# Turning the expert loop of a graph and mixture-of-experts kernel by half a block

### What is the reference?

```python
hg = jnp.einsum('nh,eih->nei', xf, Wg)
hu = jnp.einsum('nh,eih->nei', xf, Wu)
act = jax.nn.silu(hg) * hu
y = jnp.einsum('nei,ne,ehi->nh', act, cw, Wd)
shared = jax.nn.silu(xf @ Ws_g.T) * (xf @ Ws_u.T) @ Ws_d.T
y = y + shared
return (x + y.reshape(b, s, h)).astype(hidden_states.dtype)
```

### What was edited?

TensorE's order within a block becomes: gate/up half 1 of block j, the first two of its four down pieces, gate/up half 0 of block j+1, the last two down pieces. The first half 0 runs ahead of the loop. The transposes of the activations move to the middle of gate/up matmuls, and the turn of the next block's rows goes into half 1. The block's y is copied out of PSUM a block later, after the next sigmoid. All twelve remainders are made on VectorE, GpSimd makes none. The last expert is written out separately: its refills are the shared down weights, one step of the shared down product stands among its down pieces, and one gather less is done.

```diff
-            split(e, POOL_LO[0]) ... split(e, POOL_LO[1])
...
+            def second_half(e, j, x_ahead):
+                for c in range(C):
+                    if c % 2 == 0:
+                        wait_piece(pe, e, 4 + c // 2)
+                    gate_up(1, c)
+                    if c == 1 and x_ahead:
+                        x_turn(j + 1)
+                    if c == 5:
+                        turn(j, 0)
...
+            def body(e, j, last):
+                second_half(e, j, True)
+                down_first(e, j)
+                first_half(e, j + 1, int(last), lambda: turn(j, 1))
+                down_second(e, j)
...
-                    pe.wait_ge(xg_lo, 2 * j + 2)
-                    gate_up(0, range(C))
-                    pe.wait_ge(silu_s, 2 * C)
-                    gate_up(1, range(6))
-                    turn(0)
-                    gate_up(1, range(6, C))
-                    pe.wait_ge(y_out, j + 1)
-                    pe.wait_ge(aT_lo, 2 * j + 1)
-                    down(0)
-                    down(1)
-                    turn(1)
-                    x_turn(j + 1)
-                    pe.wait_ge(aT_lo, 2 * j + 2)
-                    down(2)
-                    down(3)
```

ScalarE's order in a block:

```diff
+                sigmoid(j, 0)
+                load((0, 1))
+                evict(j)
+                aT_split(j, 0)
+                x_next(j, 0)
+                load((2, 3))
+                sigmoid(j, 1)
+                x_next(j, 1)
+                load((4, 5))
+                aT_split(j, 1)
+                load((6, 7, 8, 9))
+                if last:
+                    act.wait_ge(exp_used, j + 1)
+                    load((10,))
+                    act.wait_ge(y_done, 2 * j + 4)
+                    load((11,))
```

VectorE's:

```diff
+                gated(j, 0)
+                load((0, 1))
+                aT_split(j, 0)
+                x_split(j + 1, 0)
+                load((2, 3))
+                gated(j, 1)
+                x_split(j + 1, 1)
+                load((4, 5))
+                aT_split(j, 1)
+                load(range(6, PER_EXPERT))
```

More of the change, by code:

```diff
@@ L74 @@
 GU_SPLITS = (2, 3, 3, 1, 2, 2, 2, 2)
-POOL_LO = (8, 11)
 EARLY_EXP = GU_AHEAD + sum(GU_SPLITS) - 2 * C
@@ L88, in piece_slot @@
         return (4, 5, 3, 12, 13, 14, 15, 9, 10, 11, 0, 1, 2, 3, 4, 5)[p - P_GU]
+    if p >= P_DOWN:
+        return 1 + p - P_DOWN
     return (9, 10, 11, 0, 1, 2, 3, 4, 5, 6, 7, 8)[(p - P_EXP) % PER_EXPERT]
-def dve_before(i):
-    return i - sum(k < i for k in POOL_LO)
 def raw_index(p):
@@ L230, in program @@
         raw_in = [sem(f"raw_in{i}") for i in range(EXP_RAWS)]
-        hi_done, lo_done, lo_pool = sem("hi_done"), sem("lo_done"), sem("lo_pool")
-        piece_used, exp_used = sem("piece_used"), sem("exp_used")
+        hi_done, lo_done = sem("hi_done"), sem("lo_done")
+        piece_used, exp_used, xg_used = sem("piece_used"), sem("exp_used"), sem("xg_used")
         x_in = [sem(f"x_in{t}") for t in range(T)]
@@ L283, in program @@
         kT = buf(BUF_D)
-        innerT = buf(5)
+        innerT = buf(9)
         def half_slot(p, half):
@@ L309, in wo_bank, with down_bank @@
             return 2 * t + half if t or half else 6
+        def down_bank(t, half):
+            return (4, 0, 2)[t] + half
         block = ctx.enter_context(nc.Block())
-        DVE_LO = PER_EXPERT - len(POOL_LO)
         def wait_piece(eng, e, i):
[L321 to L324, removed]
+            eng.wait_ge(lo_done, PER_EXPERT * e + (P_EXP + i + 1))
         def each_block(eng, e, body):
-            j0 = eng.value_load(blk_i[0:1, 0, bass.ds(e, 1)], min_val=0, max_val=MAX_BLOCKS - 1)
-            last = eng.value_load(blk_i[0:1, 1, bass.ds(e, 1)], min_val=0, max_val=MAX_BLOCKS - 1)
+            at = slice(e, e + 1) if isinstance(e, int) else bass.ds(e, 1)
+            j0 = eng.value_load(blk_i[0:1, 0, at], min_val=0, max_val=MAX_BLOCKS - 1)
+            last = eng.value_load(blk_i[0:1, 1, at], min_val=0, max_val=MAX_BLOCKS - 1)
             with eng.If(j0 < last):
@@ L432, in _ @@
             pool.wait_ge(c_set, n_set[0])
-            pool.dma_start(token_table.rearrange("(p c) a -> p (c a)", p=P), zero_i[:]).then_inc(y_free, 16)
+            for half in range(2):
+                r = slice(64 * half, 64 * half + 64)
+                pool.dma_start(token_table.rearrange("(p c) a -> p (c a)", p=P)[r], zero_i[r]).then_inc(y_free, 16)
             for t in range(T):
@@ L438, in _ @@
             pool.wait_ge(y_fill, 16 * (MAX_BLOCKS - EXPERTS))
-            pool.wait_ge(y_free, 16)
+            pool.wait_ge(y_free, 32)
             for n in range(T * TOP):
@@ L454, in _, with body @@
                 pool.indirect_dma_start(xg_raw[:], None, xn2_dram, bass.IndirectOffsetOnAxis(idx_now[:], 0)).then_inc(xg_in, 16)
[L456 to L471, removed]
+            def body(j, fetch):
+                if fetch:
+                    pool.wait_ge(held_done, j + 2)
+                    pool.wait_ge(xg_done, 2 * j + 4)
+                    g.tensor_copy(idx_now[:], idx[:, bass.ds(j + 2, 1)]).then_inc(idx_set, 1)
+                    pool.wait_ge(idx_set, j + 3)
+                    hold_wait()
+                    pool.indirect_dma_start(xg_raw[:], None, xn2_dram,
+                                            bass.IndirectOffsetOnAxis(idx_now[:], 0)).then_inc(xg_in, 16)
@@ L472, in body @@
                 pool.wait_ge(y_out, j + 2)
                 pool.dma_start(y_dram[bass.ds(j, 1)].rearrange("a p n -> (a p) n"), y_sb[:]).then_inc(y_free, 16)
[L474 to L479, removed]
+            with pool.Fori(0, EXPERTS - 1) as e:
+                each_block(pool, e, lambda j, last: body(j, True))
@@ L480, in _ @@
+            each_block(pool, EXPERTS - 1, lambda j, last: body(j, not last))
             blocks = pool.value_load(blk_i[0:1, 0, EXPERTS:EXPERTS + 1], min_val=1, max_val=MAX_BLOCKS)
-            pool.wait_ge(held_done, blocks + 2)
-            pool.wait_ge(y_free, 16 * blocks + 16)
+            pool.wait_ge(held_done, blocks + 1)
+            pool.wait_ge(xg_in, 16 * blocks + 16)
+            pool.wait_ge(y_free, 16 * blocks + 32)
             hold_wait()
@@ L604, in _, with x_split @@
             a.activation(scoreT[:], bank[5][0:EXPERTS, 0:NODES], ACT.Sigmoid).then_inc(score_done, 1)
[L606 to L610, removed]
+            def x_split(j, half):
+                act.wait_ge(xg_done, 2 * j + half + 1)
+                a.activation(xgT[:, 0, 4 * half:4 * half + 4, :],
+                             bank[4 + half][:].rearrange("p (c n) -> p c n", c=4), ACT.Copy).then_inc(xg_hi, 1)
             nxt = P_GU + GU_AHEAD
@@ L619, in _ @@
                 if o == C - 1:
-                    x_split(0)
+                    x_split(0, 0)
+                    x_split(0, 1)
                 for _ in range(GU_SPLITS[o]):
@@ L626, in _ @@
             act.wait_ge(route_done, 1)
-            act.sem_inc(y_out, 1)
             act.wait_ge(gu_s_done, 2 * C)
@@ L630, in _ @@
                 split(p)
[L632 to L657, removed]
-                    if last:
[L660 to L681, removed]
@@ L684, in _, with evict, sigmoid @@
-            for c in range(C):
-                a.activation(innerT[:, 0, c, :], rows[:].rearrange("p t f -> p (t f)")[:, c * NODES:(c + 1) * NODES],
-                             ACT.Copy).then_inc(s_hi, 1)
+            def evict(n):
+                act.wait_ge(y_done, 2 * n + 2)
+                act.wait_ge(y_free, 16 * n + 16)
+                a.activation(y_sb[:, 0:512], bank[6][:], ACT.Copy)
+                a.activation(y_sb[:, 512:1024], bank[7][:], ACT.Copy).then_inc(y_out, 1)
+            def sigmoid(j, half):
+                act.wait_ge(gu_done, 2 * j + half + 1)
+                a.activation(act_s[:, half, :], bank[half][:, 0:256], ACT.Sigmoid).then_inc(sig_done, 1)
@@ new lines, in aT_split, with x_next, refill @@
+            def aT_split(j, half):
+                act.wait_ge(aT_done, 2 * j + half + 1)
+                a.activation(actT[:, 0, 2 * half:2 * half + 2, :],
+                             bank[2 + half][:, 0:256].rearrange("p (c n) -> p c n", c=2), ACT.Copy).then_inc(aT_hi, 1)
+            def x_next(j, half):
+                if half == 0:
+                    act.wait_ge(xg_used, j + 1)
+                x_split(j + 1, half)
+            def refill(e, pieces, dst):
+                for k in pieces:
+                    r, n = raw_index(P_EXP + PER_EXPERT + k)
+                    act.wait_ge(raw_in[r], 16 * e + 16 * n)
+                    a.activation(hi(dst + k), raw_of(r), ACT.Copy).then_inc(hi_done, 1)
@@ new lines, in body, with load @@
+            def body(e, j, last):
+                def load(pieces):
+                    if last:
+                        refill(e, pieces, P_EXP)
+                sigmoid(j, 0)
[14 more added lines that the diff above has]
+                    load((11,))
@@ new lines, in last_body, with load @@
+            def last_body(j):
```

(228 more changed lines are left out.)

### What did one profiled run look like?

How to read it: one execution, slowest core, us unless ns; L and a number is a source line. 1 busy time by engine, 2 the same in 40 slices (tenths; PEclk the granted TensorE clock), 3 DMA queues, 4 the chain that set the end, 5 groups by cost and what they waited for, 6 DMA issues and landing times.

```text
span 890.2 us, 13524 instructions
## 1 busy us (share of the span) xinstructions
PE 834.6 (94%) x4148; PEld 705.7 (79%) x4149; DVE 639.5 (72%) x1061; ACT 446.9 (50%) x684; POOL 187.8 (21%) x186
## 2 busy tenths in 40 slices
PE   3989999999999998789999999999999999999988
PEld 2888887999999986679997777777777777777776
DVE  6673676777777774677455947999999983896655
ACT  2332413336665662153335737777776773774520
POOL 5300000000000022004300332433333342333051
PEclk9999999999999999989999999999999999999999
DMA  5843222232112122143856967999999995896156
GB/s 221 310 165 137 102 94 71 96 137 76 61 59 71 48 94 96 48 166 126 319 185 242 334 222 260 366 361 363 368 368 374 374 360 190 276 373 249 47 186 215
DMA packets 49974, 182.66 MB, mean 205 GB/s; under 512 B 6444, under 2 KB 6732, under 8 KB 49764
## 3 DMA queue, kind: packets, MB, share of 16 engines
q1 hardware_dynamic: 40932, 146.52, 45.5%
q0 software_dynamic: 9008, 35.69, 11.2%
HBM read 168.53 MB, written 19.42 MB: 211 GB/s over the span
## 4 chain that ended last, share of the span: by engine, by line
PE 64%; DVE 13%; issue 9%; ACT 9%; DMA 3%; ACTq 2%; POOL 0%; DVEq 0%; SPq 0%
PE bank L1109 20%; PE bank L1111 19%; PE bank L1110 19%; DVE ring L702 8%; ACT ring L642 6%; PE bank L1139 3%; DMA raw<-weights 2%; PE bank L1223 1%; DVE actT L702 1%; DVE ring_tail L702 1%; PE bank L1116 1%; DVE act_s L1055 1%; PE bank L1326 1%; PE bank L1283 1%; ACTq L329 1%
## 5 line engine op out<-in xcount | busy, mean ns | idle before, releaser
L702 DVE TENSOR_TENSOR ring<-raw_more,ring 128x1024 fp32r<-128x1024 f32 x102 | 146.2, 1462 | 18.5 <-ACT ring L642 18.5
L702 DVE TENSOR_TENSOR ring<-raw,ring 128x1024 fp32r<-128x1024 f32 x80 | 120.8, 1539 | 22.4 <-ACT ring L642 17.8
L1109 PE MATMUL bank<-ring,xgT 128*128 128x512 f32 x320 | 128.2, 401 | 0.0
L642 ACT ACTIVATE ring<-raw_more 128x1024 fp32r<-128x1024 f32 x124 | 126.2, 1058 | 2.3
L1111 PE MATMUL bank<-ring,xgT 128*128 128x512 f32 x320 | 126.7, 396 | 0.0
L1110 PE MATMUL bank<-ring,xgT 128*128 128x512 f32 x320 | 126.5, 395 | 0.0
L1109 PE MATMUL bank<-ring,ring_tail 128*128 128x384 f32 x352 | 122.7, 349 | 1.4 <-DVE ring L702 1.4
L1111 PE MATMUL bank<-ring,ring_tail 128*128 128x384 f32 x352 | 119.5, 340 | 0.0
L1110 PE MATMUL bank<-ring,ring_tail 128*128 128x384 f32 x352 | 119.4, 339 | 0.0
L702 DVE TENSOR_TENSOR ring_tail<-raw,ring_tail 128x1024 fp32r<-128x1024 f32 x56 | 70.3, 1261 | 34.8 <-ACT ring_tail L504 34.6
L460 POOL TENSOR_TENSOR ring<-raw_more,ring 128x1024 fp32r<-128x1024 f32 x30 | 83.3, 2776 | 0.6
(11 more groups left out here) (218 smaller groups left out, 1551.9 us busy)
## 6 DMA issues: line engine op xcount, KB each, us to landing
raw<-weights SPq DMA_DIRECT2D x140, 512.0 KB, 4.6
raw_more<-weights SPq DMA_DIRECT2D x132, 512.0 KB, 5.8
y_dram<-y_sb POOLq DMA_DIRECT2D x20, 512.0 KB, 6.3
y_dram<-x POOLq DMA_DIRECT2D x11, 512.0 KB, 10.6
res<-x SPq DMA_DIRECT2D x3, 512.0 KB, 4.1
xn_dram<-rows POOLq DMA_DIRECT2D x3, 512.0 KB, 2.9
out<-res SPq DMA_DIRECT2D x3, 512.0 KB, 6.2
bo_b<-bo SPq DMA_DIRECT2D x1, 512.0 KB, 8.5
```

The lines of the kernel that those rows point to most:

```text
L642: a.activation(hi(P_EXP + k), raw_of(r), ACT.Copy).then_inc(hi_done, 1)
L702: return v.tensor_tensor(dst, src, f32(high), ALU.subtract)
L1109: mm(ps, l_hi, r_hi, start=start, stop=False)
```

### What were the times without the change?

| | before |
|---|---|
| median of the runs | 893.92 us |
| profiled execution, span | 890.2 us |
| TensorE busy | 834.6 us (94%) |
| VectorE busy | 639.5 us (72%) |
| ScalarE busy | 446.9 us (50%) |
| GpSimd busy | 187.8 us (21%) |
| stores of y, one per block | 20 |
| weight loads of 512 KB, median from issue to landing | 4.6 us (`raw`), 5.8 us (`raw_more`) |
| TensorE waiting for the low part of the transposed activations (`actT`) | 15.2 us in 28 waits |

### Faster or slower?

Faster: a run takes 2.7% less time than it did.

The changed kernel takes 867.72 us (median of four, 867.33 to 870.86) against 893.44 us before (median of four, 892.42 to 895.10): 25.7 us less, ratio 0.9731 with a 95% interval of 0.9682 to 0.9781. The profiled execution's span goes from 890.2 us to 866.3 us.

What follows compares the result with a forecast made beforehand. TensorE, idling for the block's own activations, was taken to set the expert loop: 26 us from 16 last blocks plus perhaps 2 us gave 866 us. A DMA floor biting late made it 870 us, range 861 to 884.

Steps and rivals of the forecast that it cites:

- 1.6 us saved in each of 16 refill blocks, 26 us: Expert loop: gate/up matmuls over the activation chain remove nearly all of TensorE's 1.6 us loss in 16 last blocks, 26 us.
- Twelve remainders fit on VectorE, since they are slow only beside GpSimd: VectorE per block: twelve remainders at 1.15 us, 13.8 us, plus about 4 us other work, 17.8 us, fit in 18.5 us.
- The strongest way to a slower kernel: VectorE remainders slow from other traffic: twelve at 1.5 us plus 4 us, 22 us per expert, 925 us; chance of slower 0.11.
- A floor of 19.5 us by DMA in the long run of single-block experts: Expert loop: DMA, 0.97 of 20.08 us, bounds consecutive single-block experts at about 19.5 us, biting late; forecast 870, not 866 us.
- 2 us at the way into the shared down product: After the last expert: a shorter way into the shared down product saves perhaps 2 us.

### Why was the prediction right, and where it was wrong?

The forecast was 870 us in a range of 861 to 884 us; 867.72 us was measured. The main cause is the one that it named. TensorE sets the time of the expert loop, and in the old order it stood idle for the block's own chain of sigmoid, products, transpose and split. With gate/up matmuls of the next block placed over that chain, a block where one refill of weights follows another takes 18.55 us in place of 20.08 us, and TensorE's own work in a block is 18.11 us. That the order does most of it was shown by a run: with the new order alone, the two remainders still on GpSimd, the kernel took 871.74 us against 892.76 us before, 21.0 us less (the whole change: 25.7 us). The new order is itself several moves (the halves turned, the transposes, the next block's rows, the copy of y a block later), which no run took apart. That the number came so near owes something to luck: a floor set by DMA, which wasn't there, made the forecast 4 us too slow, and by the profiles two savings that came out 1.3 us smaller than forecast and a part ahead of the loop that came out 2.8 us longer made it too fast.

**1.6 us saved in each of 16 refill blocks, 26 us.** Right in mechanism and nearly in the sum, 25.2 us from the first turn of rows to the last expert down matmul, but not in how it is made up. Only the twelve blocks where one refill follows another gave 1.53 us each, 18.4 us. The last blocks of the four experts with two blocks gave 1.0 us each (19.13 us before, 18.11 us after), and the four blocks without a refill, at which the prediction put nothing, some 2.8 us together: the kernel before waited for the chain there too (18.6 us a block, 19.5 us for the first). So a saving that was too large in some blocks was made good by others that the sum had left out.

**Twelve remainders fit on VectorE, since they are slow only beside GpSimd.** Right. A remainder's mean goes from 1495 and 1645 ns (the two raw buffers, expert loop) to 1220 ns with GpSimd's two gone, and back to 1555 and 1464 ns when the two are put on GpSimd again in the new order. VectorE is busy for 37.45 us in 40 us, 17.4 us in a refill block of 18.55 us, where 17.8 us were forecast. The strongest way to a slower kernel, twelve remainders at 1.5 us, falls with it. The Trainium skill, "SBUF — State Buffer", section "SBUF: two separate sides", states that an operation of VectorE with two SBUF inputs and one of GpSimd that reads SBUF exclude each other on a shared pair of ports; the pair that took 4.02 us beside GpSimd and 2.35 us without it agrees. What the prediction didn't see is that this move is worth something by itself: in the old order, with all remainders on VectorE, the kernel took 883.14 us against 892.76 us, and the waits for the activations fell from 15.2 us to 6.1 us. Slow remainders stood ahead of the chain on VectorE. Its timeline in the kernel before shows it:

```profile
616.78 5.64 DVE L702 TENSOR_TENSOR ring<-raw,ring 128x1024 fp32r<-128x1024 f32 x3
622.35 0.41 DVE L1055 TENSOR_TENSOR act_s<-bank,act_s 128x256 f32<-128x256 f32 x1
```

The first of these three remainders stood beside one on GpSimd (615.93 to 619.06); three took 3.5 us in the run of the old order that has none on GpSimd. ScalarE had the sigmoid ready at 619.47, but VectorE came to the product with it only at 622.35. The parts alone give 9.6 us and 21.0 us, more together than the 25.7 us of both. The intervals are too wide to show that, but the profiles agree (9.5 us and 22.2 us in the loop, 25.2 us for both): the two parts remove the same waits, which fall from 15.2 us to 6.1 us by the move alone, to 0.2 us by the order alone and to 2.4 us by both.

**A floor of 19.5 us by DMA in the long run of single-block experts.** This step failed. It read a DMA share of 0.97 at 365 GB/s as a capacity nearly used up. In the changed kernel eight such experts in a row keep 18.55 us, DMA moves 395 GB/s at a share of 1.01, and the loads land as soon at the end of the row as at its start. DMA issues of the changed kernel between 580 and 600 us, then between 700 and 720 us (KB each, median us to landing):

```profile
raw_more<-weights SPq DMA_DIRECT2D x8, 512.0 KB, 6.0
raw<-weights SPq DMA_DIRECT2D x5, 512.0 KB, 6.5
...
raw_more<-weights SPq DMA_DIRECT2D x9, 512.0 KB, 6.0
raw<-weights SPq DMA_DIRECT2D x4, 512.0 KB, 6.8
```

In the run in which four loads of an expert covered only half the partitions DMA did fall behind, and there the landing times grew to 20 us. Nor does DMA set the new period: with two of an expert's twelve loads left out the kernel took 868.10 us, with refill blocks of 18.55 us still. The floor had put 4 us on the forecast, 870 us in place of 866 us; without it the forecast is 1.7 us from the measured time. The Trainium skill, "DMA: Bandwidth & Descriptors", section "Where 436 GB/s comes from", gives about 358 GB/s as a core's half of its HBM stack and has that side bind such loads; one core runs here, the 395 GB/s of its loop differ from that, and the measurement decides. By that figure the 7.34 MB of an expert with one block (twelve loads, a gather and a store of 0.52 MB each) would have needed 20.5 us, an estimate from that page.

**2 us at the way into the shared down product.** The net was 1.5 us in the profiles, but it is made of two things that the prediction didn't tell apart. Before, TensorE stood idle between the last expert's down product and the shared one, and then ran slowly. Timeline of TensorE in the kernel before:

```profile
849.22 0.40 PE L1111 MATMUL bank<-ring,actT 128*128 128x512 f32 x1
...
851.97 0.77 PE L1109 MATMUL bank<-ring 128*128 128x512 f32 x1 [2.35 <-DVE ring L702]
852.53 0.63 PE L1110 MATMUL bank<-ring 128*128 128x512 f32 x1
852.96 0.63 PE L1111 MATMUL bank<-ring 128*128 128x512 f32 x1
```

And in the changed kernel:

```profile
828.23 0.40 PE L1090 MATMUL bank<-ring,actT 128*128 128x512 f32 x1
828.46 0.39 PE L1088 MATMUL bank<-ring 128*128 128x512 f32 x1
828.69 0.39 PE L1089 MATMUL bank<-ring 128*128 128x512 f32 x1
```

The step of 2.75 us is gone, and so are the starts 0.43 us apart, in place of 0.23 us, that followed it until 855.4 us. By windows, two of these microseconds in the kernel before:

```profile
852.00:854.00 2.00, 2.00 (x5) 1.61 (x6) 2.00 (x5) 2.00 (x6) 0.09 (x1) 0.50 0.65 262
```

The granted clock is 0.50 there, against 1.00 in the loop: after the idle time it stood at the lower of its two levels, 1.2 in place of 2.4 GHz. Together that is some 4 us (2.5 us for the step, 1.6 us for eight matmuls). But the end is now set by the gathers of y: the last matmul starts at 859.5 us in a span of 866.3 us, and VectorE starts on the last gathered rows at 860.6 us, after an idle time that a gather ended; before, the last matmul started at 886.0 us in 890.2 us and only the last additions waited behind it. That gave back 2.6 us (6.8 us in place of 4.2 us).

**What the sum left out.** The part ahead of the loop was 2.8 us longer in the profile after. It contains the waits of the start (10.9 us for the copy of the list of edges and 5.9 us at the search for repeated edges, 10.2 us and 3.6 us before), which vary between profiles. The change isn't needed for it: in the kernel before with only the two remainders moved in the expert loop, the part ahead of the loop was 3.7 us longer than in the kernel before. What makes these waits vary stays open.

### What carries over to other kernels?

Where an engine that sets the time waits for a chain through other engines, take work of the next block that depends on nothing in the chain and put it over the chain; the gain is most of the wait with the refilling of the pipeline, here 1.53 us of the 1.97 us by which a block took longer (20.08 us) than TensorE's own work (18.11 us). Look also at what stands ahead of the chain in the queue of each engine that serves it: slow independent instructions there are waited for like a slow link of the chain (here 9.1 of 15.2 us of waits went when they did). A DMA share near 1 wasn't a floor here; look whether the time to landing grows from block to block.

### What did the runs show of the hardware that was not expected?

The DMA share hardly follows the bytes: 0.97 at 365 GB/s before, 1.01 at 395 GB/s after, 0.95 at 340 GB/s with two loads left out, and 1.02 at 333 GB/s with half-height loads.

A load of 64 partitions took as long to land as one of 128 (6.5 us against 5.9 us), and in the run with four such loads of twelve the queue fell behind until a whole load took 17 to 21 us.

GpSimd is slowed as well where it meets VectorE. A copy of 128x1 on GpSimd between gathers takes 182 ns on average in the loop of the kernel before and 494 ns in the changed one. There it takes 0.18 us at 526.66, where no remainder runs, and 0.71 us at 601.97, beside remainders on VectorE that began at 601.41. The mean in the changed kernel:

```profile
L428 POOL COPY idx_now<-idx 128x1 int32 x18 | 8.9, 494 | 20.8 <-issue 20.8
```
